# Attention-layer software pipeline: products a step later, turned outputs in even steps, extra matmuls in five places

**Trace summary.** How to read it: one execution, slowest core, us unless ns; L and a number is a source line. 1 busy time by engine, 2 the same in 40 slices (tenths; PEclk the granted TensorE clock), 3 DMA queues, 4 the chain that set the end, 5 groups by cost and what they waited for, 6 DMA issues and landing times. The chain is left out here.

```text
span 1135.1 us, 23009 instructions
## 1 busy us (share of the span) xinstructions
PE 1065.4 (94%) x7400; PEld 925.2 (82%) x7400; DVE 715.5 (63%) x2246; ACT 644.0 (57%) x1504; POOL 640.1 (56%) x774
## 2 busy tenths in 40 slices
PE   5879898799899999999999999999999998999995
PEld 4557675577799999999999999999999876888884
DVE  6787878856566656666566565665666765344345
ACT  3578778847566575675665666666566554111112
POOL 2599899964644554453563563455445575554535
PEclk9799999888999999999999999999999999999998
DMA  5623132010101101110110110110010001111101
GB/s 148 186 63 118 42 89 67 21 57 1 38 1 57 38 12 45 37 55 0 37 55 0 37 55 0 37 55 5 32 55 2 1 1 56 56 36 48 55 1 74
DMA packets 28233, 50.38 MB, mean 44 GB/s; under 512 B 4211, under 2 KB 15361, under 8 KB 27267
## 3 DMA queue, kind: packets, MB, share of 16 engines
q1 hardware_dynamic: 27552, 49.26, 13.4%
q10 hardware_dynamic: 614, 0.29, 0.1%
HBM read 44.10 MB, written 5.24 MB: 43 GB/s over the span
## 5 line engine op out<-in xcount | busy, mean ns | idle before, releaser
L200 PE MATMUL bank<-XT_hi,w_hi 128*128 128x256 f32 x768 | 218.9, 285 | 0.0
L202 PE MATMUL bank<-XT_hi,w_lo 128*128 128x256 f32 x768 | 216.6, 282 | 0.0
L201 PE MATMUL bank<-XT_lo,w_hi 128*128 128x256 f32 x768 | 215.3, 280 | 0.0
L1753 ACT ACTIVATE prob<-prob,neg_max 128x128 f32<-128x128 f32 (+1 forms) x256 | 113.3, 445 | 58.8 <-DVE neg_max L1942 58.8
L200 PEld LDWEIGHTS bank<-XT_hi,w_hi 128*128 128x128 f32 x768 | 144.9, 189 | 0.0
L201 PEld LDWEIGHTS bank<-XT_lo,w_hi 128*128 128x128 f32 x768 | 144.7, 188 | 0.0
L202 PEld LDWEIGHTS bank<-XT_hi,w_lo 128*128 128x128 f32 x768 | 144.6, 188 | 0.0
L2138 POOL TENSOR_SCALAR prob<-prob,row_inv 128x128 f32<-128x128 f32 (+1 forms) x256 | 136.1, 549 | 1.0 <-DVE row_inv L1950 1.0
L2130 POOL TENSOR_TENSOR q_rot<-q_rot,sin 128x512 f32<-128x512 f32 x64 | 82.6, 1290 | 83.0 <-ACT q_rot L1720 83.0
L200 PE MATMUL bank<-wo_hi,oT_hi 128*128 128x512 f32 x256 | 106.3, 415 | 2.8 <-DVE q_sum L1918 2.1
L461 POOL TENSOR_TENSOR prob_lo<-prob,prob_hi 128x768 f16<-128x768 f32 x64 | 105.6, 1654 | 2.8 <-ACT prob_hi L619 2.8
(11 more groups left out here) (197 smaller groups left out, 3259.1 us busy)
## 6 DMA issues: line engine op xcount, KB each, us to landing
ffn_raw<-in_ffn_w_dram SPq DMA_DIRECT2D x11, 768.0 KB, 4.4
wo_raw<-in_wo_dram SPq DMA_DIRECT2D x8, 1024.0 KB, 4.8
w_raw<-in_w_dram SPq DMA_DIRECT2D x7, 1024.0 KB, 5.8
q_aug<-q_bounce SPq DMA_DIRECT2D x48, 128.0 KB, 2.7
w_raw<-in_w_dram SPq DMA_DIRECT2D x7, 512.0 KB, 4.0
q_bounce<-q_stage SPq DMA_DIRECT2D x16, 192.0 KB, 2.1
out_dram<-X SPq DMA_DIRECT2D x8, 256.0 KB, 2.0
X<-in_x_dram SPq DMA_DIRECT2D x3, 512.0 KB, 4.2
```

Of the source, the lines that this page charges most:

```text
L200: pe.matmul(out, lh, rh, start=first, stop=False)
L201: pe.matmul(out, lh, rl, start=False, stop=False)
L202: return pe.matmul(out, ll, rh, start=False, stop=last)
L1753: act.activation(prob[:, h, c0:c1], prob[:, h, c0:c1], ACT.Exp, bias=neg_max[:, h, qb:qb + 1], scale=-1.0, accum_out=row_sum[:, h, qb:qb + ...
```

**Old kernel.**

| quantity | value |
|---|---|
| median of 3 runs | 1137.45 us (1137.45 to 1141.4) |
| profiled execution, own time | 1136.88 us |
| span of that execution | 1135.1 us |
| mean granted TensorE clock | 0.975 of full |
| PE busy | 1065.4 us, 94% |
| DVE / ACT / POOL busy | 715.5 / 644.0 / 640.1 us |
| the page's row of the clock, 40 slices | 9799999888999999999999999999999999999998 |

**Reference program.**

```python
x = x + _layernorm(_L0_attn_ref(_layernorm(x), Wq, Wkv, Wo))     # B=4, S=256, 32 heads x 16
x = x + _layernorm(_L0_ffn_ref(_layernorm(x), W, bias, A, Bf, coeffs, scales))
x = x + _layernorm(_L1_attn_ref(...)); x = x + _layernorm(_L1_ffn_ref(...))
# _L0_attn_ref: one key/value head, ALiBi bias, causal softmax
scores = jnp.einsum('bqhd,bkd->bhqk', q, k) * scale + bias
attn = jax.nn.softmax(jnp.where(causal, scores, -jnp.inf))
out = jnp.einsum('bhqk,bkd->bqhd', attn, v).reshape(b, s, h) @ Wo
# _L0_ffn_ref
out = x @ W.T + bias + einsum('bsr,eor,e->bso', x @ A.T, Bf, coeffs * scales)
```

**Modification.** The product of probabilities and values comes nine steps behind the scores where it came eight behind. The turned outputs go to steps 14 of a batch and 2, 6 and 10 of the next, where they stood in 13, 1, 5 and 9. The high and low halves of the linear layer's weights are made in other steps of batch 1. `pe_fill` issues matmuls of a 128x128 identity and a 128x256 mask in 16 bits, whose result nobody reads: twice three in each of the first seven steps, eight ahead of the last turned maxima, six in each of the first two draining steps, and twelve ahead of the last product with the values. Three and eleven turns of the identity go ahead of the last batch's two turned tiles.

```diff
--- before.py
+++ after.py
@@ -220,7 +220,7 @@
     GROUPS = STEPS // PPG
     JT = D // P
     PPJ = PAIRS // JT
-    LT, LV = 6, 8
+    LT, LV = 6, 9
     END = STEPS + 11
     PARTS = 3
     Q_PARTS = (0, 1, 0, 1, 0, 1, 2)
@@ -332,7 +332,7 @@
 
     def oT_before(i):
 
-        return sum(1 for b in range(NB) for c in range(KD) if b * PAIRS + 13 + 4 * c < i)
+        return sum(1 for b in range(NB) for c in range(KD) if b * PAIRS + 14 + 4 * c < i)
 
     def v_before(i):
 
@@ -517,8 +517,8 @@
             pool_q_lo(pl, b, 2 + s)
         if b == 0 and s in (12, 13, 14, 15):
             pool_wo_lo(pl, s - 12)
-        if b == 1 and s in (2, 4, 6, 8):
-            pool_wf_lo(pl, s // 2 - 1)
+        if b == 1 and s in (3, 5, 7, 12):
+            pool_wf_lo(pl, (3, 5, 7, 12).index(s))
         ahead["pool"](pl, b, s)
 
 
@@ -679,8 +679,8 @@
             act_exp(act, p, 1)
         if b == 0 and s in (11, 12, 13, 14):
             act_wo_hi(act, s - 11)
-        if b == 1 and s in (1, 3, 5, 7):
-            act_wf_hi(act, s // 2)
+        if b == 1 and s in (2, 4, 6, 11):
+            act_wf_hi(act, (2, 4, 6, 11).index(s))
         if 0 <= p < STEPS:
             act_prob_hi(act, p)
         if finishing(b - 2) and s == 0:
@@ -883,9 +883,9 @@
             dve_mask(dve, i, 1)
         if splits:
             dve_max(dve, i // 2 - 1)
-        if within(b - 1) and s in (1, 5, 9):
-            dve_oT(dve, b - 1, (s + 3) // 4)
-        if within(b) and s == 13:
+        if within(b - 1) and s in (2, 6, 10):
+            dve_oT(dve, b - 1, (s + 2) // 4)
+        if within(b) and s == 14:
             dve_oT(dve, b, 0)
         if norm is not None:
             norm.moments(dve, n)
@@ -971,6 +971,10 @@
                                  (xT[0][:, k, :], xT[1][:, k, :]), k == 0, k == KD - 1)
         last.then_inc(q_done, 1)
 
+    def pe_fill(pe, bank, count):
+        for n in range(count):
+            pe.matmul(ps[bank][:, 0:2 * P].rearrange("p (h q) -> p h q", h=2), ident16[:, :], late[:, :, :], start=True, stop=True)
+
     def pe_scores(pe, i, x):
 
         b, s = divmod(i, PAIRS)
@@ -987,12 +991,14 @@
 
     def pe_max(pe, g, i):
 
-        pe.wait_ge(masked, 8 * g + 8)
         if g:
             pe.wait_ge(nm_split, 3 * g)
         if oT_before(i):
             pe.wait_ge(oT_out, 2 * oT_before(i))
         pe.wait_ge(v_out, v_before(i))
+        if g == GROUPS - 1:
+            pe_fill(pe, 5, 8)
+        pe.wait_ge(masked, 8 * g + 8)
         pe.transpose(ps[5][0:8, 0:P], neg_max[:, g % 2, :], ident[:, :]).then_inc(nm_turned, 1)
 
     def pe_late(pe, p, part):
@@ -1080,18 +1086,28 @@
         p = i - LT
         if i < STEPS:
             pe_scores(pe, i, 0)
+        if i < LT + 1:
+            pe_fill(pe, 4, 3)
         if 0 <= p < STEPS:
             pe_late(pe, p, 0)
         if i < STEPS:
             pe_scores(pe, i, 1)
-        if within(b - 1) and s in (1, 5, 9):
-            pe_oT(pe, b - 1, (s + 3) // 4, i)
-        if within(b) and s == 13:
+        if i < LT + 1:
+            pe_fill(pe, 4, 3)
+        if within(b - 1) and s in (2, 6, 10):
+            pe_oT(pe, b - 1, (s + 2) // 4, i)
+        if within(b) and s == 14:
             pe_oT(pe, b, 0, i)
         if i >= 2 and i % 2 == 0 and i // 2 <= GROUPS:
             pe_max(pe, i // 2 - 1, i)
         if 0 <= p < STEPS:
             pe_late(pe, p, 1)
+        if b == NB and s < 2:
+            pe.wait_ge(masked, 8 * GROUPS)
+            pe_fill(pe, 1, 6)
+        if i - LV == STEPS - 1:
+            pe.wait_ge(exp_b, STEPS)
+            pe_fill(pe, 3, 12)
         if 0 <= i - LV < STEPS:
             pe_pv(pe, i - LV)
         pe_beside(pe, i, b, s)
@@ -1220,6 +1236,8 @@
     def last_x1T(pe, t):
         pe.wait_ge(wo_out, last * BT + t + 1)
         pe.wait_ge(ahead["lo_out"], last * BT)
+        for n in range((3, 11)[t]):
+            pe.transpose(ps[6 + t][:, 0:P], ident[:, :], ident[:, :])
         pe_x1T(pe, last, t)
 
     def last_ffn(pe, t):
```

**Outcome.** The edit cost 0.75% of the run time.

The kernel with the change takes 1148.43 us (median of 9 runs, 1144.96 to 1149.99); the kernel before took 1139.11 us beside it (1137.45 to 1142.9). The ratio is 1.0075 with a 95% interval of 1.0057 to 1.0092: slower by some 9.3 us. The spans of the two profiled executions are 1135.1 and 1148.0 us, 12.9 us apart: sums read from the two traces have to make up 12.9 us, and sums of medians 9.3.

The account below looks back on a forecast made before the run. TensorE was taken as bound half by its own work, half by waits for GpSimd, in a few stretches by its clock. 1137.45 - 4.3 - 3 + 1 = 1131.1, called 1131 us, 8 times in 10 between 1124 and 1138.

Parts of the forecast that it names:

- the later product: Product one step later: GpSimd gets a step more for the low halves; 3 us saved, the dip at 80 us included.
- the wait of 6.9 us for the low halves: TensorE's wait for GpSimd's low halves: most of its 6.9 us should go, though the wait mostly moves elsewhere.
- the low clock at 80 us: Window at 80 us, granted clock 0.66, 3.4 us of full-clock work lost; included in the 3 us for the later product.
- the normalised outputs: TensorE's wait of 6.5 us for them was to stay, since the turn moves by the same step as the product.
- The extra matmuls: Hold the clock through first layer's drain and last batch's turned tiles: 4.3 us saved, 1 us charged for 88 additions.
- the last batch's turned tiles: Window at 270 us, granted clock 0.62: up to 3.8 us come back if the clock holds, half counted.
- the 4.9 us lost there: Drain of the first layer, windows at 220 and 230 us: up to 4.9 us come back, half counted.
- The moved weight parts: Linear layer's weight halves made in other steps: the same work elsewhere, zero.
- The strongest way to the other side: Fills fail to hold the clock and delay ready work, product later, additions cost some 5 us: 1142 us; slower given 0.07.

**Why the prediction was wrong.**

**The main cause.** The kernel became 9.3 us slower, mostly because a wait moved next to expensive work. With the product a step later and the turned outputs in even steps, TensorE waits for GpSimd's normalised outputs in step 2 of a batch (1.19 us in step 34), behind a wait for the row maxima (0.58 us) and right ahead of the linear layer's products. Before, the wait for these outputs stood a step earlier (0.77 us). The granted clock now falls to the level of 1.2 GHz, 0.50 and 0.52 in two windows of 6 us in which TensorE is busy nearly all the time, in batches 2 and 3 (counted from 0). The two blocks of two steps took 10.7 us each where they had taken 7.6 and 7.1. With 14 idle matmuls in each of those two steps the clock stayed at 1.00, the blocks took 8.1 and 7.7 us, and the whole change took 1143.39 instead of 1148.43 us. The same matmuls in the kernel with only the product and the turns moved took it from 1145.1 to 1141.81 us. So 5.0 of the 9.3 us, a little over half, are shown to be this. The turned outputs by themselves do not do it in full: with them alone moved the kernel took 1140.87 us against 1138.23, and one of the two blocks was slow. The product alone was not moved in any run.

The Trainium skill's page "TensorE: Matmul & The Clock Gate", in its Part 1 on the clock gate, says that the throttled state is the default and that activity releases it. The trace agrees: behind the waits of step 34 the granted clock was 0.50, and it stayed at 1.00 when TensorE was kept busy through them.

**The step that failed: the later product, forecast at -3 us.** The prediction took 3 us off for it, as it gives GpSimd a step more for the low halves. The product and the turns alone, without any extra matmul, took 1145.1 us against 1138.23, +6.9 us. The prediction read the waits as a sum that can only shrink or move. One half was right: the wait of 6.9 us for the low halves went, and steps 20 to 26, around the low clock at 80 us that was counted in, fell from 21.2 to 17.7 us in that kernel. But with the whole change TensorE waited for VectorE's output sum (13.1 us, 0.8 before) and longer for the normalised outputs (9.8 us, 6.5 before), which the prediction had kept constant "since the turn moves with it by the same step". It never asked what TensorE does right behind the turn in its new step, and there lay the cost.

**The extra matmuls, forecast at -4.3 us and +1 for themselves.** The sign was right where nothing else was changed: with the moved weight parts they took 1135.86 us against 1138.23, -2.4 us, against a net -3.3. That it came out this near is in part luck, for the way to it is not shown. At the last batch's turned tiles, counted at half of 3.8 us, TensorE's work went from 0.2 us early to 3.1 us early, and the granted clock there rose from 0.57 to 1.00. But those tiles took 13.3 to 13.5 us (16.3 before) also in kernels that have no extra matmul there: 13.3 with only the product and the turns changed, and 13.5 with only the weight parts moved. And 1.5 of the 3 us went again at about 950 us. These are the rows of the kernel before and then of the one with the extra matmuls and moved parts:

```profile
272.00:284.00 12.00, 10.65 (x33) 8.21 (x33) 7.61 (x14) 8.42 (x15) 2.25 (x2) 0.57 0.00 0
```

```profile
272.00:284.00 12.00, 9.71 (x50) 7.44 (x48) 7.50 (x14) 8.53 (x16) 2.18 (x3) 1.00 0.01 1
```

But in the drain both fell to the half clock (0.57 in 8 us from 234 us before, 0.59 in 8 us from 232 us with the extra matmuls), so little of the 4.9 us lost there, of which half was counted, came back.

**The moved weight parts, forecast at zero,** took 1138.73 us against 1138.23, ratio 0.9998 (0.9982 to 1.0015). The sum was right. In the profiled execution it hides two differences of some 3 us that cancel, a longer drain (27.6 us against 24.9) and the shorter turned tiles.

**The strongest way to the other side, 1142 us,** was sought in the cost of the extra matmuls and in one later step of drain. Most of the loss is there without those matmuls, and the drain is some 3 us longer. No term of the prediction, on either side, let a moved wait lower the clock for the work behind it.

**What stays open.** The parts do not add up: +6.9 for the product and the turns and -2.4 for the rest make +4.5, and the whole is +9.3. Some 3 us of that gap are the turned tiles: both parts ran them 3 us faster, and the whole change can gain that only once. Steps 20 to 26 gained less together (19.4 us) than with the product and the turns alone (17.7; 21.2 before). And the opening was slower: with the whole change the first 14 steps took 39.3 us, and 38.8 with the 28 idle matmuls of steps 34 and 50 added, where before they took 37.8; there VectorE waited for the third batch's load. The kernel with the extra matmuls and moved parts alone took 37.4, and that with the product and the turns alone 36.4, so neither part does it by itself. Why they do together is not known. Below is VectorE's timeline after the change; before, that wait was 0.28 us.

```profile
30.95 0.69 DVE L156 BATCH_NORM_STATS2 ln_six<-X 128x6 f32<-128x512 f32 x1 [1.85 <-DMA X<-in_x_dram]
```

Another low stretch lies at the head of the second layer's feed-forward part, near 950 us, code that the change does not touch. The granted clock over 20 us there was 1.00 in the kernel before (from 940 us) and 0.83 after (from 950 us), and TensorE's work fell back by 2.8 us. In the six other kernels with the later product or the extra matmuls it fell back by 1.4 to 1.6 us, with the turned outputs alone or the weight parts alone moved by at most 0.1. What sets it off is not known.

The drain took about 3 us more in every kernel with the later product (27.8 to 28.6 us against 24.9). The traces show where: the third batch's first linear tile ran there at 0.59 (236 to 240 us) where before it had 1.00 (225 to 229 us), as in the two blocks. No run held the clock in that place, and with the weight parts alone moved the same products ran at 0.50 too and the drain took 27.6 us, behind waits of 1.27 and 0.53 us that had been 1.08 and 0.52. So the later product need not be its cause.

**What to carry to other kernels.**

Before moving a wait, look at what its engine does right behind it: waits of about a microsecond ahead of a run of long matmuls can cost more than themselves through the clock (3.2 us for a block whose waits were 0.58 and 1.19 us, where they had been 0.24 and 0.74). The longest row in a list of waits is a suspect and no more; compare the lengths of the same steps in both traces first, as the place of the loss says where to look, and then test the suspect by a change in that place alone. Idle matmuls can be worth their place in a wait that stands just ahead of the densest work: here 14 in each of two steps won 3.3 and 5.0 us. And a gain of 2 or 3 us is not to be credited to an edit because the clock rose somewhere: look at the same place in kernels without that edit.

**What the hardware showed that was not expected.**

- The lost clock says little until one asks where it is lost. Summing (1 - granted clock) times 2 us over windows of 2 us from 40 to 300 us gives 17.2 us before and 17.7 us after, for a time 9.3 us longer. With the extra matmuls and moved parts alone it gives 6.8 us, for a time only 2.4 us shorter.
- The same code can run a stretch at either level. The last batch's turned tiles ran at 0.57 in the kernel before, and at 1.00 in the kernel with only the product and the turns changed, which has no extra matmul there. From their first matmul to the one behind their last product they took 16.3 us before and with the turned outputs alone moved, and 13.3 to 13.5 us in all eight others. The window of the kernel with the product and the turns:

```profile
282.00:294.00 12.00, 9.20 (x44) 7.15 (x45) 7.80 (x14) 8.73 (x15) 2.42 (x2) 1.00 0.00 0
```

- The executions of one and the same kernel differ in this way too. Eighteen of the kernel before took 1132.58 to 1145.27 us; the mean granted clock was 0.981 in the fastest and 0.970 in the slowest.
- Several short waits came ahead of the fall, and no long one: up to step 34's turned output TensorE had waited 0.74, 0.58 and 1.19 us, between 119.8 and 124.1 us. The kernel before had waited 0.77, 0.24 and 0.74 us around the same step and kept 1.00.
